# A dual-path Mamba2 kernel: the decay exponents of the Bands blocks as f32 products with constants, with compact exponentials and a masked Gram

## The edit

In Bands blocks the exponents are formed at once for all tiles: with the tokens of a tile on the partitions, target position t of a 16-token sequence needs the sum of dt*A over the positions after the source up to t, which is one f32 product of dt*A (128 x 128: tile halves and heads) with a constant 0/-1 matrix. Fifteen such matrices (`later`) cover t = 1 to 15, and a small bf16 product (`posh`, `farm`) puts -30000 where the target is ahead of the source. The four PSUM banks then hold 16 positions x 128 columns; four exponentials write them into a compact buffer `ec`, without the columns of other sequences. The weighting reads `ec` broadcast over the four sequences that share a 64-token half and multiplies it by a Gram copy in which ScalarE has set other sequences to zero by a per-partition scale (`own`), and writes into a slot of `em`. In Bands blocks `decays`, `exps`, `split_cum`, `turn_parts`, `rows_of_cum` and `target_rows` fall away; Time blocks keep them. To make room in SBUF, the gated y is formed in place in `yg` (`yt` goes), `rest` shares a buffer with `dtn`, `w3s` takes the place of `later` near the end and is loaded there, and the templates lie in the space of `ec`.

```diff
+        if kind(n) == 0:
+            t.one("cum", n)
+        else:
+            t.four("spread", n)
...
+            const(pool.memset(later[:], -1.0))
+            select(later[:], [[0, BANDS - 1], [-1, P]], -1, 1, ALU.is_ge, 0.0)
+            select(later[:].rearrange("p j (b v) -> p j b v", v=BANDS), [[1, BANDS - 1], [BANDS, P // BANDS], [0, BANDS]],
+                   1, -1, ALU.is_ge, 0.0)
...
+            def spread_dt(n):
+
+                if n == NBATCH:
+                    pe.wait_ge(s_const, n_const[4])
+                pe.wait_ge(s_dta, n + 1)
+                for g in range(RING):
+                    o = take("spread", n, g)
+                    pe.matmul(o.rearrange("p (t c) -> p t c", c=P), posh[:], farm[:, 4 * g:4 * g + 4].rearrange(
+                        "p (t o) -> p t o", o=1).to_broadcast([P, 4, P]), start=True, stop=False, skip_group_check=True)
+                    for t in range(max(4 * g, 1), 4 * g + 4):
+                        mm = pe.matmul(o[:, P * (t - 4 * g):P * (t - 4 * g + 1)], later[:, t - 1, :], dta[:],
+                                       start=False, stop=(t == 4 * g + 3), skip_group_check=True)
+                    filled(mm, "spread", n, g)
...
             def decays(n, i):
+                if kind(n):
+                    return
...
-                               em[rows, p % EM_SLOTS, 2 * q + r, lo:hi],
+                               em[rows, p % EM_SLOTS, 2 * q + r, lo:hi] if kind(k) == 0 else
+                               slot[rows, first, 2 * q + r, :],
...
                 if more:
-                    sum_dt(n)
+                    if kind(n) == 0:
+                        sum_dt(n)
+                    else:
+                        spread_dt(n)
                     project_raw(n)
                 mix_states(k, 5)
                 project_out(k, 1)
                 if more:
                     project_x(n, 0)
-                    turn_parts(n)
+                    if kind(n) == 0:
+                        turn_parts(n)
...
+            def exps_spread(n):
...
+                for g in range(RING):
+                    o = filled("spread", n, g)
+                    emptied(act.activation(ec[n % 2].rearrange("p (c t) -> p c t", t=BANDS)[:, :, 4 * g:4 * g + 4],
+                                           o.rearrange("p (t c) -> p c t", c=P), ACT.Exp), "spread", n, g)
...
+            def mask_gram(n):
+
+                act.wait_ge(s_w, NPAIR * (n - 1))
+                for j in range(4):
+                    filled("gram", n, j)
+                to = gs[n % 2][:].rearrange("p a b -> p (a b)")[:, 0:NPAIR * T].rearrange(
+                    "p (j m v t) -> p j m v t", j=4, m=4, v=4)
+                of = rings[:, :, 0:2 * T].rearrange("p j (m v t) -> p j m v t", m=4, v=4)
+                for v in range(4):
+                    ins = act.activation(to[:, :, :, v, :], of[:, :, :, v, :], ACT.Copy, scale=own[:, v:v + 1])
+                ins.then_inc(s_gram, 4)
+                act.wait_ge(s_gram, 4 * n + 4)
+                for j in range(4):
+                    act.nop().then_inc(s_read[j], 1)
...
                 square_second(k)
+                if more and kind(n):
+                    exps_spread(n)
...
+            def weigh_spread(n, i):
...
+                every = [P, 2, HEADS, HALF // BANDS, BANDS]
+                dve.tensor_tensor(
+                    slot_of(p).rearrange("p (m h v t) -> p m h v t", m=2, h=HEADS, t=BANDS),
+                    ec[n % 2][:, 2 * T * i:2 * T * (i + 1)].rearrange("p (m h o t) -> p m h o t", m=2, o=1, t=BANDS
+                                                                      ).to_broadcast(every),
+                    gs[n % 2][:].rearrange("p a b -> p (a b)")[:, T * i:T * (i + 1)].rearrange(
+                        "p (m o v t) -> p m o v t", m=2, o=1, t=BANDS).to_broadcast(every),
+                    ALU.mult).then_inc(s_w, 1)
...
+                if more and kind(n) == 0:
+                    split_cum(n)
                 if more:
-                    split_cum(n)
                     add_tap(n, 0)
...
-                if more:
+                if more and kind(n) == 0:
                     rows_of_cum(n)
```

More of the change, by code:

```diff
@@ L65 @@
 R_HIGH = QUAD
-R_SEQ = R_HIGH + NPART * HEADS
 R_TOK = HALF
 LL, LH, HH = range(3)
-BLOCKS = ((LL, LH, HH), (LL, HH))
+BLOCKS = (LL, LH, HH)
 EM_SLOTS = 4
@@ L79, in kind, with nth, before_time @@
     return pass_of(k) % 2
+def nth(n):
+    return NBATCH * (n // (2 * NBATCH)) + n % NBATCH
+def before_time(n):
+    return n - 1 if n % NBATCH else n - NBATCH - 1
 class Turns:
@@ L93, in seg, with fixed @@
     def seg(self, k, i):
-        if k < NBLOCK:
-            for blk in BLOCKS[kind(k)]:
+        if k < NBLOCK and kind(k) == 0:
+            for blk in BLOCKS:
                 self.take("seg", k, i, blk)
+    def fixed(self, name, n):
+        for j in range(RING):
+            self.turn[name, n, j] = (j, self.count[j])
+            self.count[j] += 1
     def one(self, name, n, c=0):
@@ L141, in ring_turns @@
         t.seg(k, 7)
-        t.one("cum", n)
+        if kind(n) == 0:
+            t.one("cum", n)
+        else:
+            t.four("spread", n)
         t.two("x", n, 1)
         t.two("x", n, 0)
-        t.one("parts", n)
+        if kind(n) == 0:
+            t.one("parts", n)
         t.two("bc", n)
@@ L148, in ring_turns @@
         t.two("z", n, 1)
-        t.four("gram", n)
+        if kind(n) == 0:
+            t.four("gram", n)
+        else:
+            t.fixed("gram", n)
         t.one("mean", n + 1, 0)
@@ L180, in build @@
         turn, ring_total = ring_turns()
-        ring = [ctx.enter_context(nc.psum_tensor(f"ring{i}", [P, CK], F32)) for i in range(RING)]
+        rings = ctx.enter_context(nc.psum_tensor("ring", [P, RING, CK], F32))
+        ring = [rings[:, i, :] for i in range(RING)]
         xtb = ctx.enter_context(nc.psum_tensor("xtb", [P, CK], F32))
@@ L190, in build @@
         identb = sb("identb", [P, P], BF16)
-        tri = [sb("tri_time", [P, P]), sb("tri_bands", [P, P])]
+        tri = sb("tri", [P, P])
+        later = sb("later", [P, BANDS - 1, P])
+        posh = sb("posh", [P, P], BF16)
+        farm = sb("farm", [P, BANDS], BF16)
+        own = sb("own", [P, HALF // BANDS])
         lows = sb("lows", [P, P])
@@ L233, in build @@
         dta = sb("dta", [P, P])
-        rest = sb("rest", [P, P])
-        parts = [sb(f"parts{s}", [P, NPAIR, HALF], BF16) for s in range(2)]
+        rest = dtn
+        parts = sb("parts", [P, NPAIR, HALF], BF16)
         lt = sb("lt", [P, 2, 2, NPAIR, HALF], BF16)
@@ L335, in build @@
         w2s = [by_expert(t[:].rearrange("p a t -> p (a t)")[:, 0:HE * HID]) for t in (h_t, h_b)]
-        w3s = sb("w3s", [P, E, C])
+        w3s = later[:].rearrange("p j s -> p (j s)")[:, 0:E * C].rearrange("p (e c) -> p e c", c=C)
         target = x_b[:, 0:TOK // 2].bitcast(BF16).rearrange("p (e t) -> p e t", e=E)
@@ L344, in build @@
         xturn = [yg[u][:].rearrange("p a t -> p (a t)") for u in range(2)]
-        yout = [t[:].rearrange("p (i c) -> p i c", c=C) for t in yt]
+        yout = [eca[:, CK * u:CK * (u + 1)].rearrange("p (i c) -> p i c", c=C) for u in range(2)]
         picked = [t[1][:, 0:2 * NSP * C].rearrange("p (k t c) -> p k t c", k=2, c=C) for t in (xs, zs)]
@@ L455, in token_rows, with slot_of, em_free, spread_or_cum @@
                 :, 8 * half + first:8 * half + first + count, :]
-        def rt_dmas(n):
-            return 2 * len(BLOCKS[kind(n)])
         def rt_count(n):
-            return 16 * sum(rt_dmas(m) for m in range(n + 1))
+            return 16 * 2 * len(BLOCKS) * (nth(n) + 1)
+        def slot_of(p):
+            return emf[:, 1024 * (p % EM_SLOTS):1024 * (p % EM_SLOTS + 1)]
+        def em_free(n, i):
+            if kind(n) == 0 and n and n % (2 * NBATCH) == 0 and i < EM_SLOTS:
+                return NPAIR * (n - 1) + (6, 7, 8, 8)[i]
+            return NPAIR * n + i - EM_SLOTS + 1
+        def spread_or_cum(n):
+            return ("cum", n, 0) if kind(n) == 0 else ("spread", n, RING - 1)
         block = ctx.enter_context(nc.Block())
@@ L489, in _ @@
                 const(pool.memset(wdt[u][:], 0.0))
-            const(pool.memset(tri[0][:], -1.0))
-            select(tri[0][:], [[1, P]], 0, -1, ALU.is_ge, 0.0)
-            const(pool.memset(tri[0][0:HALF, HALF:P], 0.0))
+            const(pool.memset(tri[:], -1.0))
+            select(tri[:], [[1, P]], 0, -1, ALU.is_ge, 0.0)
+            const(pool.memset(tri[0:HALF, HALF:P], 0.0))
             const(pool.memset(lows[:], 0.0))
@@ L500, in _ @@
             n_const[0] = made[0]
[L502 to L508, removed]
+            const(pool.memset(parts[:], 0.0))
+            for ab in range(2):
+                rows = slice(HALF * ab, HALF * (ab + 1))
+                const(pool.memset(parts[rows, :, R_TGT + NPART * ab:R_TGT + NPART * (ab + 1)], 1.0))
             const(pool.memset(tok1h[:], 0.0))
@@ L544, in _ @@
```

(75 more changed lines are left out.)

59 lines of the change are left out of this document (27 added, 32 removed).

## The program it belongs to

```python
def mamba2(x, Win, conv_w, conv_b, dt_bias, A_log, D, gnorm, Wout):
    zxbcdt = x @ Win
    ...
    xBC = silu(conv_b + sum(xp[:, k:k + l, :] * conv_w[k] for k in range(4)))
    ...
    dt = softplus(dt + dt_bias)
    dA = exp(dt * -exp(A_log))
    xdt = xh * dt[..., None]                       # 8 heads of 16
    def step(h, inp):
        h = dA_t[:, :, None, None] * h + xdt_t[..., None] * B_t[:, None, None, :]
        return (h, einsum('bhpn,bn->bhp', h, C_t))
    ...
    y = (y + D[None, None, :, None] * xh).reshape(b, l, 128) * silu(z)
    return rmsnorm(y, gnorm) @ Wout

for i in range(6):
    xt = xt + mamba2(rmsnorm(xt), time weights of i)     # 32 sequences of 128
    xb = xb + mamba2(rmsnorm(xb), bands weights of i)    # 256 sequences of 16
```

## The kernel as it stood

| | |
|---|---|
| three executions | 1094.29, 1092.32, 1089.27 us; median 1092.32 us |
| profiled execution, span from first to last instruction | 1085.8 us |
| TensorE matmul busy (modelled) | 955.8 us, 88% |
| VectorE busy | 850.2 us, 78% |
| ScalarE busy | 780.4 us, 72% |
| GpSimd busy | 350.1 us, 32% |
| chain that ended last | TensorE 50%, issue 17%, ScalarE 14%, VectorE 12%, GpSimd 4% |
| mean granted TensorE clock | 0.984 of full speed |

### Profiler output for the unedited kernel

The page is one execution under the profiler, slowest core; times in us unless marked ns, Lnnn a source line. Parts: engine busy times, 40 slices in busy tenths (PEclk is TensorE's granted clock), DMA queues, the critical chain, the costliest instruction groups (busy, mean ns, idle before and its releaser), DMA issues.

```text
span 1085.8 us, 47657 instructions
## 1 busy us (share of the span) xinstructions
PE 955.8 (88%) x20374; PEld 563.1 (52%) x20374; DVE 850.2 (78%) x1362; ACT 780.4 (72%) x1520; POOL 350.1 (32%) x391
## 2 busy tenths in 40 slices
PE   4899888899888988898899989998899989799995
PEld 2455545555454544554555545554555545458862
DVE  5689787888977887888889878987698877775464
ACT  3788787887778877878878788887789876433331
POOL 8611131131221401311313223113123123575375
PEclk9899999999999999999999999999999999899997
DMA  3403101100111101011001011011011002256631
GB/s 76 152 16 101 33 16 36 42 17 15 23 35 34 38 3 33 17 36 43 17 15 32 25 34 38 3 35 34 17 42 37 15 15 81 62 144 171 155 76 40
DMA packets 111754, 50.36 MB, mean 46 GB/s; under 512 B 85752, under 2 KB 104504, under 8 KB 111544
## 3 DMA queue, kind: packets, MB, share of 16 engines
q1 hardware_dynamic: 98072, 41.54, 14.8%
q0 software_dynamic: 3072, 3.15, 1.1%
q10 hardware_dynamic: 10400, 2.62, 1.1%
HBM read 24.66 MB, written 10.49 MB: 32 GB/s over the span
## 4 chain that ended last, share of the span: by engine, by line
PE 50%; issue 17%; ACT 14%; DVE 12%; POOL 4%; DMA 1%; SPq 0%; ACTq 0%; DVEq 0%; POOLq 0%
PE ybank L1121 9%; PE ring L1026 8%; PE ring L1101 4%; PE ring L1060 4%; ACT em L1493 3%; PE oss L1136 3%; PE ring L1046 3%; DVE em L1939 3%; PE ring L978 2%; PE ring L1037 2%; PE oss L1139 2%; POOL xs L656 2%; DVE yt L1946 2%; POOL zs L656 2%; ACT gs L1575 2%
## 5 line engine op out<-in xcount | busy, mean ns | idle before, releaser
L1939 DVE TENSOR_TENSOR em<-em,gs 128x1536 f32<-128x1536 f32 (+1 forms) x192 | 300.3, 1583 | 11.5 <-ACT em L1493 10.7
L1493 ACT ACTIVATE em<-ring 128x512 f32<-128x512 f32 x480 | 248.8, 598 | 25.2 <-PE ring L1101 20.9
L1121 PE MATMUL ybank<-em,xdt 64*32 64x64 f32 (+1 forms) x12288 | 180.1, 237 | 26.5 <-issue 25.3
L1121 PEld LDWEIGHTS ybank<-em,xdt 64*32 64x32 f32 x12288 | 150.5, 105 | 88.1 <-issue 60.4
L597 POOL TENSOR_TENSOR ysq<-yg 128x512 f32<-128x512 f32 x72 | 84.5, 1173 | 279.3 <-DVE yg L1959 279.3
L1101 PE MATMUL ring<-rt,lt 128*64 128x512 bf16 x960 | 145.6, 392 | 20.2 <-ACT em L1493 11.7
L1967 DVE TENSOR_TENSOR on<-oss,rr 128x256 f32<-128x256 f32 x96 | 40.4, 421 | 79.3 <-ACT rr L1510 74.4
L604 POOL TENSOR_TENSOR x_t<-on,x_b 128x256 f32<-128x256 f32 x48 | 41.7, 869 | 182.1 <-DVE on L1967 182.1
L1946 DVE SCALAR_TENSOR_TENSOR yt<-xs,col,ybank 128x256 f32<-128x256 f32 x192 | 83.1, 474 | 21.2 <-PE ybank L1121 21.1
L1101 PEld LDWEIGHTS ring<-rt,lt 128*64 128x64 bf16 x960 | 44.4, 109 | 105.3 <-issue 41.3
L604 POOL TENSOR_TENSOR x_b<-on,x_b 128x256 f32<-128x256 f32 x48 | 35.0, 730 | 194.4 <-DVE on L1967 194.4
(11 more groups left out here) (311 smaller groups left out, 1816.2 us busy)
## 6 DMA issues: line engine op xcount, KB each, us to landing
x_b<-x_t SPq DMA_DIRECT2D x48, 128.0 KB
rt<-wcat SPq DMA_DIRECT2D x64, 96.0 KB, 2.1
cm<-bc SPq DMA_DIRECT2D x24, 224.0 KB, 2.6
rt<-lt SPq DMA_DIRECT2D x120, 24.0 KB
sorted_y<-yt ACTq DMA_DIRECT2D x10, 256.0 KB
sorted_x<-h_b SPq DMA_DIRECT2D x4, 512.0 KB, 4.4
cw<-in_L_conv_t_cw SPq DMA_DIRECT2D x6, 320.0 KB
cw<-in_L_conv_b_cw SPq DMA_DIRECT2D x6, 320.0 KB, 3.3
```

The costliest lines, as they stand in the source:

```text
L1121: mm = pe.matmul(ybank[QUAD * q:QUAD * (q + 1), ab, to:to + hi - lo], xdt[m % 2][rows, 8 * (i % 2) + 4 * first + q, r, :], em[rows, p % EM ...
L1493: emptied(act.activation(em[:, p % EM_SLOTS, :, HALF * j:HALF * (j + 1)], o.rearrange("p (h t) -> p h t", h=HEADS), ACT.Exp), "seg", n, i, ...
L1939: dve.tensor_tensor(e, e, gs[n % 2][:, i:i + 1, 0:wide].to_broadcast([P, HEADS, wide]), ALU.mult).then_inc(s_w, 1)
```

## Measured

New time over old: 1.0531, so slower.

The changed kernel took 1150.44 us (median of four, 1142.65 to 1157.71) against 1092.09 us; the ratio is 1.0531, with a 95% interval of 1.0477 to 1.0584. It is slower by 58 us, more than the forecast 30 us and outside the range.

What follows compares the result with a forecast made beforehand. The prediction took TensorE to set the pace around the change. Per pair of Bands blocks 9.4 - 3.1 + 0.8 = 7.1 us, six pairs 43 us, shaded to 30 us: 1122 us, range 1095 to 1142 us.

Steps and rivals of the forecast that it cites:

- The new run stands on the path: Stage ahead of the tiles: fifteen f32 and four bf16 products add 6.0 us in one run; stage grows 4.7 us.
- The removed turning of the parts: Stage ahead of the tiles: eight transposes fall away, 0.6 us less per Bands block.
- A pair of tile stages gives back 3.1 us: Tile stages without decay matmuls: 2.5 us back in the first batch's, about 0.6 us in the second's.
- TensorE sets the pace: Around the change: TensorE busy 15.84 of 16.6 us before the Gram, then 17.08 of 21.0 and 15.60 of 16.7 us.
- The mean waits for all four masked copies: After the Gram: the mean must wait until all four masked copies are done, 0.4 us more.
- The shading from 43 to 30 us: Whole kernel: loss of 43 us over six pairs lowered to 30 us, since first-stage waits may close further.
- The other side: f32 products overlap weight loads at 0.22 us, both tile stages shrink 4.3 us: about 1075 us; chance of over 0.5% faster 0.17.

## Looking back

### Why the prediction was wrong

The main cause of the loss: the exponents of a Bands block became one run of 19 products on TensorE, 4.3 us long, and the raw projection started only at its end; the 32 decay matmuls that left the tile stage in exchange returned no time there. From dt projection to raw projection, the stage with that run, the two batches' Bands blocks grew by 4.1 and 4.25 us, 50 us over twelve blocks; the tile stages grew by 15 us over six pairs, and the Time blocks gave back 4 us. With the fifteen f32 products left out, the kernel took 1119.1 us instead of 1150.4 us; by stages 25 us of that came from the stage with the run, 13 us from the second batch's tile stage, and some 5 us were lost in Time blocks.

- *The new run stands on the path: 6.0 us of products, and the stage ahead of the tiles grows by 4.7 us a block.* The path was right, the price was not. The run took 4.3 us, as a product cost 0.22 us and not 0.33 us, and from dt projection to Gram the blocks grew by 4.0 and 4.2 us. The 0.33 us was the step from one lone product to the product of the next line; inside the run the step is shorter.
- *The removed turning of the parts (eight transposes, 0.6 us a block) comes off.* Wrong: the projection that followed it came 1.0 us earlier, and the next one waited 1.03 us for ScalarE to empty the ring. From the raw projection to the Gram the stage kept its 14 us.
- *A pair of tile stages gives back 3.1 us of the 8.4 us of decay matmuls.* This is the step that failed. The first batch's stage went from 15.65 to 15.46 us, and the second's from 15.28 to 17.98 us: the pair lost 2.5 us, 15 us over six pairs where 19 us were expected back. The error lay in reading 17.08 of 21.0 and 15.60 of 16.7 us of busy TensorE as "TensorE sets the pace", and 5 us in which VectorE was not busy, in the slowest of six blocks, as room to shrink. Putting 32 equal matmuls a block back in their places as filler gave 1138.8 us, not slower than the 1150.4 us without them. Their work had filled time in which the stage waited anyway: TensorE's idle time in it rose from 2.31 to 5.01 and from 2.47 to 6.25 us when they left, and fell to 2.67 and 2.80 us with the filler. With the fifteen products and the mask of the Gram both left out, so that little but the removal was left, a pair of tile stages gave back 1.1 us.
- *The mean waits for all four masked copies, 0.4 us.* The wait is there and larger (1.49 and 0.57 us in the two batches' blocks), but copying the Gram bank by bank without the mask gave 1145.4 us, 5 us less, which its interval does not set apart from nothing.
- *The shading from 43 to 30 us.* It went the wrong way: the unshaded sum would have given 1135 us.
- *The other side: 0.22 us a product, and both tile stages shrink by 4.3 us.* It had the price right and missed in the same place, the tile stages, which lengthened by 2.5 us a pair.

For a pair of Bands blocks, then, the stages ahead of the tiles grew by 8.2 us (forecast 9.4) and the tile stages by 2.5 us (forecast: 2.3 us less, with the mean's wait), and the Time blocks took 0.7 us less: 10.0 us in place of 7.1.

What TensorE waited for in the tile stages differs by batch. In the first batch's it was VectorE (0.61 us a block before, 2.92 us after) and the masked copies (1.49 us). In the second batch's, 2.65 of the 3.78 us of added idle time are stalls of up to 3.17 us without a wait of the program, 1.67 us a block before and 4.32 us after. The traces show what these stalls are. The instruction queue brought 161 packets of 16 KB, one for every 256 or 257 of the 41308 instructions (matmuls, weight loads and semaphore instructions) recorded for TensorE. Count these in order of their starts, in groups of 256 numbered from 0. From block 2 to block 22, in this kernel, in the kernel before and in all seven edited ones, the matmul behind each such stall over 0.15 us is number 193 to 195 of its group, and this place was in no group reached sooner than 1.19 us after the packet with the group's number (packets numbered from 1) had landed. So in these stalls TensorE waits for its own instructions. The Trainium skill, "Runtime: NRT & Kernel Launch", section "Instruction fetch mechanics", says that an engine's instructions come in blocks of 256 and that the cost of crossing a block is mostly hidden. The packet size here agrees, and 26 of the 132 crossings in these blocks of the changed kernel were not hidden.

Over these blocks the stalls add up to 32.0 us before and 33.9 us after, so the change moved them into the second batch's tile stage more than it added to them. In these runs they grew where less held TensorE up between its matmuls, and shrank where more did: with half of the weighing, which left the kernel at 1149.3 us, they were 52.0 us, as the wait for VectorE shrank and the stalls took its place; with the filler they were 25.6 us. With the residual crossing cut to an eighth, at 1148.5 us, they were 35.4 us, so that traffic does not make them. With the fifteen products left out, the decays are gone as well and the second batch's tile stage has 1.61 us of them a block, so the missing decays alone do not explain the 4.32 us. What makes a packet start late was not isolated.

The granted clock adds to this. Its mean fell from 0.984 to 0.960, which by (1 - 0.960) x 2 x 1147 is 92 us at 1.2 GHz instead of 2.4 GHz, against 35 us before; other executions of the kernel before had 0.972 to 0.983. In a second batch's tile stage the granted clock was 0.76: it fell after a stall of 1.15 us and again after one of 3.17 us, and a row of four matmul instructions of the output projection took 1.12 us instead of 0.65. With the filler the mean was 0.973, 62 us at the lower level. In the first batch's Time blocks, from dt projection to raw projection, 5.69 of 7.18 us ran at the lower level after the change; with the filler none did, and the stage took 5.55 us, with 0.5 us less of waiting for ScalarE. How much of the 58 us is clock alone was not separated from the stalls ahead of it. The Trainium skill, "TensorE: Matmul & The Clock Gate", Part 1, describes such a gate that throttles after idle time; the order of the rows here, first the gap and then the long matmuls, agrees.

### What to carry to other kernels

A busy share of 90% does not say that an engine sets a stage's length: before counting removed work as gain, look for what ends the waits next to it, or put dummy work in and see whether the stage gets longer. Read a stage from all its blocks, as one of them can be the slowest by some microseconds. Work moved from a stage with waits into the path of another costs its time there, however much cheaper it is in sum. A step that takes all banks of a shared ring at once has a floor set by how soon the reader's list comes to empty them. And where an engine stalls without a wait, count its instructions: here such stalls stood at one place in every 256 and were the supply of instructions, and taking out another wait lengthened them.

### What the runs showed of the hardware

- Fifteen f32 products of 128x128 with a new 128x128 stationary side each went out at 0.22 us apiece, and the four 512-wide bf16 products between them at 0.21 to 0.23 us each (4.31 us for the run).
- Added matmuls can be free: 384 of them, 57.0 us of busy time, left the kernel no slower and its mean granted clock higher, 0.973 against 0.960.
- TensorE's instructions came in 16 KB packets, 161 for 41308 recorded instructions. All its stalls over 0.15 us between blocks 2 and 22 for which the profile shows no wait stood at number 193 to 195 of a group of 256 and ended 1.19 to 1.77 us after the group's packet had landed; the longest was 3.17 us.
- VectorE's product with both inputs broadcast in runs of 16 elements, written to another place, took 1.33 to 1.35 us for 1024 elements, as the product in place before with one broadcast input (1.33 us).
